# A graph-attention layer and a masked-attention layer in one kernel: the mask of one group in four moves to VectorE, and several rings get deeper

### What does this kernel compute?

```python
# layer 0, per head: hp = h @ W
e = leaky_relu(f_src[:, :, None] + f_dst[:, None, :], 0.2)
e = where(adj > 0, e, -9e15)
x = layernorm(x + elu(softmax(e) @ hp))
# layer 1, per head: q from x, k from x2, v given, scale = 64 ** -0.5
scores = where(adj > 0, q @ k.T * scale, -9e15)
x = layernorm(x + softmax(scores) @ v)
```

### What was edited?

- In groups with `g % 4 == 1` TensorE adds no mask. VectorE multiplies `E` in place by 1/EDGE and by the adjacency itself (0 or EDGE) before it makes `plo`. For these tiles the buffer `mT` holds the adjacency, for the others its negation.
- VectorE makes `mpos` and `mneg` for two pairs in one operation each; `steps`, `mpos` and `mneg` have eight buffers instead of four, and `mneg` now comes before the low part.
- `plo` has four buffers instead of two, `strip` and `strip_no` four instead of one, `adj_s` and `adj_n` two instead of one. The adjacency is loaded one strip further ahead.
- The negated strip is made by a bitwise xor instead of a multiply and add, and neither made nor stored for the tiles that VectorE masks.

```diff
+    MASKS = 8
-            adj_s = sb(main, "adj_s", [P, SUB, HALF], I32)
-            adj_n = sb(main, "adj_n", [P, SUB, HALF], BF16)
-            strip = sb(main, "strip", [P, 2, IB], F8)
-            strip_no = sb(main, "strip_no", [P, 2, IB], F8)
+            adj_s = sb(main, "adj_s", [P, 2, SUB, HALF], I32)
+            adj_n = sb(main, "adj_n", [P, 2, SUB, HALF], BF16)
+            strip = sb(main, "strip", [P, RING, 2, IB], F8)
+            strip_no = sb(main, "strip_no", [P, RING, 2, IB], F8)
...
-            steps = sb(main, "steps", [P, RING, 2, IB], F8)
+            steps = sb(main, "steps", [P, MASKS, 2, IB], F8)
...
-            plo = sb(main, "plo", [P, 2, 2 * IB], F16)
+            plo = sb(main, "plo", [P, RING, 2 * IB], F16)
...
+            def on_pe(g):
+                return g % RING != 1
...
-                            nc.tensor.matmul(dst, kT[:, jt * P : (jt + 1) * P], qT[:, i, 1 - t, :], start=False, stop=False)
-                            last = nc.tensor.matmul(dst, maskI[:], nmT[:, jt, :], start=False, stop=True)
+                            last = nc.tensor.matmul(dst, kT[:, jt * P : (jt + 1) * P], qT[:, i, 1 - t, :], start=False, stop=not on_pe(g))
+                            if on_pe(g):
+                                last = nc.tensor.matmul(dst, maskI[:], mT[:, jt, :], start=False, stop=True)
...
-                        need(act, mpos_made, n - 3)
+                        need(act, mpos_made, n - MASKS + 1)
...
-                        need(act, strip_no_made, n)
-                        need(act, strip_out, n * 16)
+                        if on_pe(n):
+                            need(act, strip_no_made, turned_before(n - RING + 1))
+                        need(act, strip_out[n % RING], n // RING * 16)
...
-                        dve.wait_ge(step_ready, n + 1)
-                        need(dve, gat_done, n - 3)
+                        dve.wait_ge(step_ready, n + 2)
+                        need(dve, gat_done, n + 2 - MASKS)
                         nc.vector.tensor_tensor(
-                            words(mpos[:, p % RING, :]), words(steps[:, p % RING].rearrange("p t n -> p (t n)")), edges(p), ALU.bitwise_and
-                        ).then_inc(mpos_made, 1)
+                            both(mpos, p), words(steps[:, p % MASKS : p % MASKS + 2].rearrange("p r t n -> p (r t n)")), edges(p), ALU.bitwise_and
+                        ).then_inc(mpos_made, 2)
...
+                    def masked(s, g):
+                        if s.masked_anew:
+                            dve.wait_ge(mT_in[g // 2], s.ab * 32)
+                        if s.A == 0 and g == 1:
+                            dve.wait_ge(nm0_made, 12)
+                        dve.wait_ge(e_ready, s.A * GROUPS + g + 1)
+                        nc.vector.scalar_tensor_tensor(
+                            E[:, g % RING, :], E[:, g % RING, :], 1.0 / EDGE, mT[:, 2 * g : 2 * g + 2, :].rearrange("p t n -> p (t n)"), ALU.mult, ALU.mult
+                        ).then_inc(em_done, 1)
+                        dve.wait_ge(em_done, s.A * EM + g // RING + 1)
...
-                        need(dve, pv_done, m - 1)
-                        nc.vector.tensor_tensor(plo[:, g % 2, :], E[:, g % RING, :], Ehi[:, g % RING, :], ALU.subtract).then_inc(plo_done, 1)
+                        need(dve, pv_done, m + 1 - RING)
+                        nc.vector.tensor_tensor(plo[:, g % RING, :], E[:, g % RING, :], Ehi[:, g % RING, :], ALU.subtract).then_inc(plo_done, 1)
...
                         for k in range(PAIRS):
-                            if s.gat:
+                            if s.gat and k % 2 == 0:
                                 positive(s, k)
+                                negative(s, k)
+                            if s.att and not on_pe(k):
+                                masked(s, k)
                             if s.att:
                                 low_part(s, k)
-                            if s.gat:
-                                negative(s, k)
```

More of the change, by code:

```diff
@@ L496, in bass_gat_then_masked_attention @@
             HB = SUB * F1
-            nmT = sb(main, "nmT", [P, NT, IB], F8)
-            adj_s = sb(main, "adj_s", [P, SUB, HALF], I32)
-            adj_n = sb(main, "adj_n", [P, SUB, HALF], BF16)
-            strip = sb(main, "strip", [P, 2, IB], F8)
-            strip_no = sb(main, "strip_no", [P, 2, IB], F8)
+            mT = sb(main, "mT", [P, NT, IB], F8)
+            adj_s = sb(main, "adj_s", [P, 2, SUB, HALF], I32)
+            adj_n = sb(main, "adj_n", [P, 2, SUB, HALF], BF16)
+            strip = sb(main, "strip", [P, RING, 2, IB], F8)
+            strip_no = sb(main, "strip_no", [P, RING, 2, IB], F8)
+            every = sb(main, "every", [P, 2 * IB], F8)
             uw = sb(main, "uw", [P, NT, 2 * UW], F16)
@@ L580, in bass_gat_then_masked_attention @@
             adjT_in = named("adjT_in", 8)
-            nmT_in = named("nmT_in", 8)
+            mT_in = named("mT_in", 8)
             nm0_made = sem(main, "nm0_made")
-            adj_in = sem(main, "adj_in")
+            adj_in = named("adj_in", 2)
             adjn_ready = sem(main, "adjn_ready")
@@ L598, in bass_gat_then_masked_attention @@
             plo_done = sem(main, "plo_done")
+            em_done = sem(main, "em_done")
             pv_done = sem(main, "pv_done")
@@ L640, in bass_gat_then_masked_attention, with turned_before @@
             STRIPS = 2 * (NB - 1) * H
+            def on_pe(g):
+                return g % RING != 1
+            def turned_before(n):
+                return n - (n + 2) // RING
+            EM = GROUPS // RING
             def rows8(t, c):
@@ L673, in store_strip, with load_mT @@
                         sp.wait_ge(strip_made, n + 1)
-                        sp.dma_start(adjT_d[b, :, t : t + 2, :], strip[:]).then_inc(strip_out, 16)
-                        sp.wait_ge(strip_no_made, n + 1)
-                        sp.dma_start(nmT_d[b, :, t : t + 2, :], strip_no[:]).then_inc(strip_no_out, 16)
+                        sp.dma_start(adjT_d[b, :, t : t + 2, :], strip[:, n % RING]).then_inc(strip_out[n % RING], 16)
+                        if on_pe(n):
+                            sp.wait_ge(strip_no_made, turned_before(n + 1))
+                            sp.dma_start(nmT_d[b, :, t : t + 2, :], strip_no[:, n % RING]).then_inc(strip_no_out[n % RING], 16)
                     def load_adjT(s, c):
-                        sp.wait_ge(strip_out, 16 * (2 * (s.gb * H + c) + 2))
+                        for n in (2 * (s.gb * H + c), 2 * (s.gb * H + c) + 1):
+                            sp.wait_ge(strip_out[n % RING], n // RING * 16 + 16)
                         sp.wait_ge(mneg_made, s.T * PAIRS + 2 * c + 2)
                         sp.dma_start(rows4(adjT, c), adjT_d[s.gb + 1, :, c * 4 : (c + 1) * 4, :]).then_inc(adjT_in[c], 16)
-                    def load_nmT(s, c):
+                    def load_mT(s, c):
                         sp.wait_ge(s_ready, s.A * GROUPS + 2 * c + 2)
-                        sp.dma_start(rows4(nmT, c), nmT_d[s.ab + 1, :, c * 4 : (c + 1) * 4, :]).then_inc(nmT_in[c], 16)
+                        if c % 2 == 0:
+                            sp.wait_ge(em_done, s.A * EM + c // 2 + 1)
+                            for t, d in ((c * 4, nmT_d), (c * 4 + 2, adjT_d)):
+                                sp.dma_start(mT[:, t : t + 2, :], d[s.ab + 1, :, t : t + 2, :]).then_inc(mT_in[c], 16)
+                        else:
+                            sp.dma_start(rows4(mT, c), nmT_d[s.ab + 1, :, c * 4 : (c + 1) * 4, :]).then_inc(mT_in[c], 16)
                     def load_kv(t):
@@ L702, in _ @@
                     load_adj(0)
+                    load_adj(1)
                     load_src(0)
@@ L745, in _ @@
                                 store_kT(t // 2 - 1)
-                            if c == 0 and 2 * T + 1 < STRIPS:
+                            if c == 0 and 2 * T + 2 < STRIPS:
                                 sp.wait_ge(adjn_ready, 2 * T + 1)
-                                load_adj(2 * T + 1)
+                                load_adj(2 * T + 2)
                             if c == 1 and 2 * T < STRIPS:
                                 store_strip(2 * T)
-                            if c == 1 and 2 * T + 2 < STRIPS:
+                            if c == 1 and 2 * T + 3 < STRIPS:
                                 sp.wait_ge(adjn_ready, 2 * T + 2)
-                                load_adj(2 * T + 2)
+                                load_adj(2 * T + 3)
                             if c == 1 and s.att and s.ah == 1 and s.ab < NB - 1:
@@ L765, in _ @@
                     sp.wait_ge(out_done, 16 * NB)
-                    sp.wait_ge(strip_out, 16 * STRIPS)
-                    sp.wait_ge(strip_no_out, 16 * STRIPS)
+                    for i in range(RING):
+                        sp.wait_ge(strip_out[i], 16 * (STRIPS // RING))
+                        if on_pe(i):
```

(53 more changed lines are left out.)

24 lines of the change are left out of this document (12 added, 12 removed).

### What does the profiler show before the change?

The page is one execution under the profiler, slowest core; times in us unless marked ns, Lnnn a source line. Parts: engine busy times, 40 slices in busy tenths (PEclk is TensorE's granted clock), DMA queues, the critical chain, the costliest instruction groups (busy, mean ns, idle before and its releaser), DMA issues.

```text
span 3638.8 us, 148268 instructions
## 1 busy us (share of the span) xinstructions
PE 3332.9 (92%) x65921; PEld 2498.2 (69%) x65921; DVE 2589.4 (71%) x3698; ACT 2797.6 (77%) x3751; POOL 1376.7 (38%) x1110
## 2 busy tenths in 40 slices
PE   4956776999899999999899999999999999999998
PEld 3446665777677767777677767776777767776665
DVE  4558775777777777777677777777777777666665
ACT  3456667888888888888888888888888888886654
POOL 3557773333433334334333353334433332223100
PEclk9977778999999999999999999999999999999999
DMA  5477873445444444444454544444444434322221
GB/s 179 147 226 204 231 232 121 140 124 160 131 150 128 146 123 144 148 134 151 121 156 124 156 131 143 137 139 136 143 147 132 141 110 125 99 79 81 77 68 46
DMA packets 308703, 501.36 MB, mean 138 GB/s; under 512 B 27352, under 2 KB 162520, under 8 KB 308056
## 3 DMA queue, kind: packets, MB, share of 16 engines
q1 hardware_dynamic: 308064, 491.88, 44.8%
HBM read 419.95 MB, written 71.83 MB: 135 GB/s over the span
## 4 chain that ended last, share of the span: by engine, by line
PE 69%; issue 8%; ACT 6%; POOL 5%; DMA 3%; DVE 2%; SPq 1%; POOLq 0%; ACTq 0%; DVEq 0%
PE ps_all L1020 20%; PE ps_all L1038 18%; PE ps_all L1003 12%; PE ps_all L1004 10%; PE ps_all L984 6%; ACT steps L1082 3%; ACT E L1093 2%; PE ps_all L1002 2%; DMA adj_s<-in_adj_dram 1%; DMA adjT_scratch<-strip 1%; POOL qq L876 1%; PE ps_all L955 1%; ACT qq L1135 1%; PE ps_all L967 1%; DVE mneg L1199 1%
## 5 line engine op out<-in xcount | busy, mean ns | idle before, releaser
L1205 DVE TENSOR_TENSOR plo<-E 128x1024 f16<-128x1024 f32 x1024 | 1295.3, 1266 | 730.7 <-PE ps_all L1038 515.2
L1093 ACT ACTIVATE E<-ps_all,shift_h 128x1024 f32<-128x1024 f32 x1024 | 1139.4, 1113 | 484.7 <-PE ps_all L1004 436.1
L1082 ACT ACTIVATE steps<-src_bc,dst_up 128x512 fp8e4<-128x512 f32 x2048 | 1347.6, 712 | 17.8 <-DMA src_bc<-src_scratch 14.0
L1038 PE MATMUL ps_all<-vs,E 128*128 128x65 f16 x16384 | 897.8, 195 | 5.1 <-DVE plo L1205 4.1
L1020 PEld LDWEIGHTS ps_all<-uw,mpos 128*128 128x128 fp8e4 x16384 | 651.7, 100 | 338.4 <-issue 72.8
L1038 PE MATMUL ps_all<-vs,plo 128*128 128x65 f16 x8192 | 864.3, 192 | 0.9 <-issue 0.9
L1038 PEld LDWEIGHTS ps_all<-vs,E 128*128 128x128 bf16 x16384 | 811.7, 98 | 43.7 <-DVE plo L1205 5.2
L1020 PE MATMUL ps_all<-uw,mpos 128*128 128x65 f16 x16384 | 692.5, 196 | 119.6 <-DVE mpos L1193 108.7
L1003 PE MATMUL ps_all<-qT,kT 128*128 128x512 f16 x2048 | 786.4, 384 | 0.0
L1004 PE MATMUL ps_all<-nmT,maskI 128*128 128x512 fp8e4 x2048 | 782.3, 382 | 0.0
L1038 PEld LDWEIGHTS ps_all<-vs,plo 128*128 128x128 f16 x8192 | 767.5, 100 | 1.0 <-issue 1.0
(11 more groups left out here) (113 smaller groups left out, 2170.4 us busy)
## 6 DMA issues: line engine op xcount, KB each, us to landing
uw<-uw_scratch SPq DMA_DIRECT2D x256, 520.0 KB, 4.0
vs<-v_scratch SPq DMA_DIRECT2D x256, 260.0 KB, 4.2
kT<-kT_scratch SPq DMA_DIRECT2D x256, 256.0 KB, 3.3
adj_s<-in_adj_dram SPq DMA_DIRECT2D x112, 512.0 KB, 5.1
uw_scratch<-uws SPq DMA_DIRECT2D x16, 1040.0 KB, 5.0
src_bc<-src_scratch SPq DMA_DIRECT2D x64, 256.0 KB, 4.2
adjT_scratch<-strip SPq DMA_DIRECT2D x112, 128.0 KB, 3.9
nmT_scratch<-strip_no SPq DMA_DIRECT2D x112, 128.0 KB, 3.6
```

The costliest lines, as they stand in the source:

```text
L1038: last = nc.tensor.matmul(psO[:, r, :], w, vs[:, jt, half * F1 : (half + 1) * F1], start=(jt == 0 and r == 0 and n == 0), stop=(jt == NT - ...
L1082: last = act.activation(steps[:, p % RING, t, :], src_bc[:, s.i, :], ACT.Relu, bias=dst_up[:, jt, s.gh : s.gh + 1], scale=STEP_UP, saturat ...
L1093: act.activation(E[:, g % RING, :], psS[g % 2], ACT.Exp, bias=shift_h[:, s.i : s.i + 1], scale=SCALE).then_inc(e_ready, 1)
L1205: nc.vector.tensor_tensor(plo[:, g % 2, :], E[:, g % RING, :], Ehi[:, g % RING, :], ALU.subtract).then_inc(plo_done, 1)
```

### What were the times without the change?

| | before |
|---|---|
| time, median of 3 (lowest to highest) | 3649.92 us (3644.22 to 3650.77) |
| the profiled execution's own time | 3640.63 us |
| its span | 3638.8 us |
| TensorE matmul busy | 3332.9 us, 92% |
| ScalarE busy | 2797.6 us, 77% |
| VectorE busy | 2589.4 us, 71% |
| GpSimd busy | 1376.7 us, 38% |
| TensorE's share of the chain that ended last | 69% |

### What happened to the run time?

New time over old: 0.9744, so faster.

The changed kernel takes 3555.83 us (median, 3549.25 to 3557.85) beside 3648.39 us of the kernel before in the same runs: a ratio of 0.9744, 95% interval 0.9727 to 0.9761. That is 92.6 us off, where the prediction had 130 (3520 us); the time lies inside the range of 3485 to 3570 us.

The account below looks back on a forecast made before the run. TensorE was taken to set the pace where both layers overlap, DMA and VectorE to weigh in the early stage; 3650 - 102 (TensorE's masks) - 28 (early buffers) = 3520 us, range 3485 to 3570.

Parts of the forecast that it names:

- nearly all of 110 us: Second layer's mask matmuls in every fourth group: 256 x 2 x 0.215 us leave TensorE, nearly all on the path, also in the tail.
- 102 us were counted: Gain from mask matmuls taken off TensorE: 110 us, of which 8 us are let be lost to extra latency.
- 0.85 us per pair instead of 1.10: VectorE's mask operations: joining pairs saves fixed cost, 0.50 + 0.60 us per pair becoming about 0.85.
- the forecast's slow rival: VectorE's masking pass at half rate, 2.5 us, plus the wait for two step pairs: period 3.2 us, about 3720 us; slower 0.06.
- the 8 us set aside for it: Part of TensorE's 110 us allowed to be lost to the masking pass's extra latency before the low part.
- The rival of the prediction: Masking pass of 2.5 us between exponential and low part makes VectorE set a 3.2 us period: about 3720 us; slower 0.06.
- 28 of at most 60 us: Early stage: strip and adjacency buffers end 84.8 us idling; DMA allows about 60 of 300 us, its serial queue halves it: 28.

### Why was the prediction right in direction and too large?

The main cause of the measured outcome: two independent gains, and a loss that the change carries with it. The strip and adjacency buffers give 42 us (alone 3593.42 beside 3635.72 us), nearly all before the second layer starts. The mask matmuls taken from TensorE give about 80 us: the change with `mpos` and `mneg` made for single pairs stands at a ratio of 0.9661, the kernel with the buffers alone at 0.9883, and the difference is 0.0222 of 3636 us (72 us between the two traces). These two also differ in the deeper rings and the xor; with all of that and the pairing kept, and only the masks of the fourth groups given back to TensorE, the ratio is 0.9957 against 0.9744, 77 us. And making VectorE's masks for two pairs at once, both ahead of the low part, costs about 30 us: with that alone undone the kernel took 3515.99 beside 3635.82 us, a ratio of 0.9661 against 0.9744 for the whole change.

Point by point:

- That TensorE sets the pace, that a mask matmul holds it 0.215 us, and that nearly all of 110 us lies on the path: right in mechanism, too large in size: 102 us were counted, about 80 came. A slot is one head of one block of rows, and a block has eight. In an ordinary slot with both layers, the fifth to the eighth, TensorE was busy 47.80 of 47.80 us before, and the slot fell by 1.5 of the 1.7 us taken out. In the tail a slot of the second layer alone fell by the full 1.7, from 33.0 to 31.3 us, but only the last six of the ten did, and the stretch gave 10 of 17 us. In the first three slots of a block, which also carry the normalisation between the layers, TensorE was not busy throughout (51.05 of 58.0 us in a first slot), and there, with single pairs, the saving left 0.8, 0.5 and 0.0 us (57.0, 53.1 and 49.5 to 56.2, 52.6 and 49.5). The step that failed was reading the average of a 400 us window, 386 of 400 busy, as if every slot in it were full.

In that first slot of the kernel before, the chain of work that ended last leaves TensorE for more than half of the slot (start, us, what):

```profile
1702.79 0.45 PE ps_all L955 x8
1704.33 0.82 issue
...
1721.05 1.20 DVE stats L1232 x2
...
1727.69 1.16 POOL rstd L863
...
1733.25 1.41 ACT X L1118 x2
...
1735.88 1.01 ACT E L1093
1736.94 1.04 PE ps_all L984 x4
```

From 1704.33 to 1736.94 us, 32.6 of 58.0, it runs over ScalarE, VectorE and GpSimd, through the statistics, the deviation `rstd` and the scaling of `X`; along that chain, work taken off TensorE has nothing to shorten there.

- That pairing saves fixed cost, 0.85 us per pair instead of 1.10: the saving came, 0.81 us per pair ((816 + 813) / 2 ns). The sum gave pairing no cost, and that step failed: only the forecast's slow rival named the wait for two pairs' steps, and tied it to a masking pass of 2.5 us. The low part of a group, which TensorE's weighing waits for, now stands in VectorE's queue behind both masks of two pairs, and those wait for the steps of the next pair, which ScalarE makes only after this group's exponential. TensorE's wait for the low part is 46.8 us in the changed kernel and 9.9 us with single pairs; with all masks on TensorE it is 31.8 us with pairing and 4.3 us without. Not all of that is lost: with single pairs TensorE waits longer for `mneg`, which then stands behind the low part. The lines of the gathers, first of the changed kernel, then of that with single pairs:

```profile
L1046 PE MATMUL ps_all<-uw,mpos 128*128 128x65 f16 x16384 | 678.0, 194 | 106.7 <-DVE mpos L1225 98.4
...
L1046 PE MATMUL ps_all<-uw,mneg 128*128 128x65 f16 x16384 | 684.7, 196 | 30.2 <-DVE mneg L1231 22.4
```

```profile
L1046 PE MATMUL ps_all<-uw,mpos 128*128 128x65 f16 x16384 | 679.1, 195 | 94.2 <-DVE mpos L1225 85.5
...
L1046 PE MATMUL ps_all<-uw,mneg 128*128 128x65 f16 x16384 | 687.0, 196 | 47.4 <-DVE mneg L1231 43.0
```

TensorE's waits for `mpos`, `mneg` and the low part together are 167.6 us with pairing and 138.4 us without; with all masks on TensorE they are 159.8 and 130.7 us. The differences, 29 us both, come near the 30 and 27 us by which the times differ. VectorE's busy time is no guide here: with pairing it is 2731.3 us, without 2876.0 us, and the kernel with the busier VectorE is the faster one.

The changed kernel shows the mechanism in one of its first slots. VectorE's timeline (start, duration in us, what):

```profile
1661.24 1.76 DVE L1225 TENSOR_TENSOR mpos<-steps,adjT 128x512 int32<-128x512 int32 x1
1663.11 1.57 DVE L1231 TENSOR_TENSOR mneg<-adjT,mpos 128x512 int32<-128x512 int32 x1
1664.60 2.29 DVE L1249 TENSOR_TENSOR plo<-E 128x1024 f16<-128x1024 f32 x1
...
1668.00 1.20 DVE L1240 SCALAR_TENSOR_TENSOR E<-E,mT 128x1024 f32<-128x1024 f32 x1
1669.24 1.23 DVE L1249 TENSOR_TENSOR plo<-E 128x1024 f16<-128x1024 f32 x1
...
1672.54 0.69 DVE L1225 TENSOR_TENSOR mpos<-steps,adjT 128x512 int32<-128x512 int32 x1 [0.33 <-DVE mv L1292]
1673.34 0.69 DVE L1231 TENSOR_TENSOR mneg<-adjT,mpos 128x512 int32<-128x512 int32 x1
1673.95 2.35 DVE L1249 TENSOR_TENSOR plo<-E 128x1024 f16<-128x1024 f32 x2
```

GpSimd's timeline of the same kernel over the same time:

```profile
1658.99 6.81 POOL L895 TENSOR_TENSOR X<-X,G 128x512 f32<-128x512 f32 x4 [0.18 <-POOL G L865]
```

and TensorE's weighing that waited:

```profile
1667.03 0.22 PE L1064 MATMUL ps_all<-vs,E 128*128 128x65 f16 x2 [1.63 <-DVE plo L1249]
```

Both masks of two pairs stand ahead of the low part that starts at 1664.60. While GpSimd adds the first layer's result to `X`, from 1658.99 to 1665.80 us, `mpos` takes 1.76 us, `mneg` 1.57 and the low part 2.29; the same operations at 1672.54 and 1673.34, after the adds, take 0.69 us each, and two low parts 2.35 together. So 3.36 us of mask work, half of it for a pair that is not yet due, go ahead of the low part at the worst time, and TensorE idles 1.63 us at the end of it. The Trainium skill, page "SBUF — State Buffer", section "SBUF: two separate sides", says that a VectorE operation with two inputs from SBUF and a GpSimd operation that reads SBUF exclude each other on a shared pair of ports for a whole instruction; the trace agrees in so far as both engines' work stretches where they overlap: `mpos` takes 1.76 against 0.69 us, and the four adds take 1.70 us each, where the shortest of the kernel's 32 such adds takes 1.27.

Some ten microseconds later the other half shows, the wait for the next pair's steps. VectorE's timeline of the changed kernel:

```profile
1683.06 0.69 DVE L1225 TENSOR_TENSOR mpos<-steps,adjT 128x512 int32<-128x512 int32 x1 [6.76 <-ACT steps L1108]
1683.85 0.69 DVE L1231 TENSOR_TENSOR mneg<-adjT,mpos 128x512 int32<-128x512 int32 x1
1684.46 1.22 DVE L1249 TENSOR_TENSOR plo<-E 128x1024 f16<-128x1024 f32 x1
```

and ScalarE's:

```profile
1679.13 1.09 ACT L1119 ACTIVATE E<-ps_all,shift_h 128x1024 f32<-128x1024 f32 x1
1680.13 1.51 ACT L1145 ACTIVATE X<-X,lead,rstd 128x512 f32<-128x512 f32 x2
1681.54 1.32 ACT L1108 ACTIVATE steps<-src_bc,dst_up 128x512 fp8e4<-128x512 f32 x2
```

The exponential that starts at 1679.13 ends at 1680.22, but its low part starts at 1684.46: VectorE stands 6.76 us at `mpos`, for the steps that ScalarE ends at 1682.86 behind two scalings of `X`. With single pairs the low part does not wait for the next pair's steps. The same place in the timelines of the kernel with single pairs, ScalarE's and VectorE's:

```profile
1657.60 1.09 ACT L1119 ACTIVATE E<-ps_all,shift_h 128x1024 f32<-128x1024 f32 x1
```

```profile
1658.72 1.23 DVE L1249 TENSOR_TENSOR plo<-E 128x1024 f16<-128x1024 f32 x1 [0.52 <-ACT E L1119]
```

The exponential ends at 1658.69 and its low part starts at 1658.72. At this second place TensorE itself was waiting for ScalarE; the wait is shown for its order, not for its cost.

- That the masking pass takes 1.27 us and its latency hides: it takes 1.41 us in the mean, 1.20 undisturbed (at 1668.00 above), and it hides: with the pass left out the ratio was 0.9748, with it 0.9744, so the 8 us set aside for it were not needed. The rival of the prediction, a pass of 2.5 us that makes VectorE the pace, is refuted by that. The Trainium skill, page "Vector Engine (DVE) Microarchitecture Reference", section "7. Points that are easy to get wrong", says that such a scalar-tensor-tensor operation with two SBUF sources that aren't bf16 runs at half throughput; the trace shows no halving, 1.20 us against 1.23 us for the plain two-input low part behind it, of the same 128 x 1024 elements.

- That four low-part buffers remove most of VectorE's waiting, so that the extra latency hides: the wait for TensorE did go, 515 us before and none among the waits of the low part after, but the ring need not be what took it away, and its depth bought nothing where it was tried: with all masks on TensorE and the masks paired, the kernel takes 0.9957 of the time before with four buffers and with two, and with two the low part waits only 9.1 us for TensorE. No run changes the ring alone with single pairs.

- That the early stage gives 28 of at most 60 us: the right mechanism, sized too low: 42 us. DMA went from a share of 0.80 to 0.93; the serial DMA queue did not give half of it back. In the chain of the kernel before, between 200 and 620 us, the adjacency's loads and the strips' stores came by turns and took 12.6% and 11.3% of it; with the buffers ScalarE's 84.8 us of waiting for the store are gone.

Taken together, 102 + 28 were forecast and about 80 + 42 - 30 came, 92 us. That the time still lies inside the range is partly luck: the 14 us that the buffers gave beyond the forecast made up for part of the 22 us missing on TensorE's side and of the 30 us that pairing cost. What stays open is how much each part of the first three slots of a block bounds them. The normalisation between the layers, which passes from GpSimd to VectorE, to GpSimd again and to ScalarE there, is the likely bound, as the chain above suggests, but no run took it apart; and 21 us of TensorE work put back into the first two slots of each block, as matmuls of zeros in the changed kernel, made it 19 us slower by the ratios (13 by the traces), so that TensorE is not free there either. The 2.1 us by which a first slot grew are even more than the 1.7 us put into it, and the runs do not show why.

### What carries over to other kernels?

Joining operations on an engine that works through its queue in order saved their fixed cost here (0.81 against 1.10 us per pair) but moved back what stands behind them in the queue: before joining, find the result that the bounding engine waits for, and see whether it now stands behind an operand that isn't due yet. A lower busy time of the joined engine is no proof of gain. And when work is taken off the engine that sets the pace, count the gain slot by slot, at full price only where that engine is busy throughout.

### What did the runs show that was not expected?

The masks and the low part stretch by up to 2.6 times where GpSimd's two-input operations run beside them (`mpos` 1.76 us against 0.69), and GpSimd seems to pay too: for the same work it is busy 1376.7 us before, 1516.0 us in the changed kernel, 1395.6 us with single pairs, and 1364.7 us with paired masks but without VectorE's masking pass, so that the two together seem to make it. With TensorE masking nothing of the fourth group, leaving VectorE's pass out as well made the ordinary slot longer, 46.5 against 46.1 us; that is the same 0.4 us that pairing costs in an ordinary slot where TensorE makes every mask, and the cause wasn't looked for.
